# Moving DMA issues between queues and places, and running expert blocks two at a time, in a fused attention and expert layer

### Which function is being tuned?

```python
xn = layernorm(x)                              # x: 8 x 512 x 128
q, k, v = heads(xn @ w_q.T), heads(xn @ w_k.T), heads(xn @ w_v.T)   # 16 heads of 8
q, k = rotary(q) / sqrt(8), rotary(k)
scores = q @ k.T + einsum("bhqd,qkd->bhqk", q, rel)     # rel = rel_emb[clip(k - q, -32, 32) + 32]
attn = softmax(where(causal, scores, -1e18))
ctx = attn @ v + einsum("bhqk,qkd->bhqd", attn, rel)
a = merge(ctx) @ w_o.T

P = softmax(xn @ Wg)                           # 8 experts, top 2 kept
Pn = P * top2mask / (sum(P * top2mask) + 1e-9)
h = gelu(xn @ W1[e] + b1[e])                   # 128 -> 512, exact gelu
y = sum_e (h @ W2[e] + b2[e]) * Pn[e]          # 512 -> 128
return x + a + y
```

### What was edited?

- w2 is issued at tile 58, not at tile 43 (where all scatters have been queued).
- Expert blocks come in bursts of two every five tiles, not of four every eleven. A row load (FX) and its transposition still cover four blocks.
- Gathers of y and the reads of z are issued nine tiles ahead of their sums (XG), and SP no longer waits for the sum right behind them. The last element's reload and sum come after the last tile.
- The zero stores into xg_d go from SP, behind the prologue, to ScalarE's queue, at its start. The stores of xnT_d go from SP to ScalarE's queue.
- Moments of the layer norm are taken for all chunks early, and GpSimd computes the reciprocal deviations in three groups (1, 3 and 4 chunks) in place of eight.
- The scratch windows are stored between other x loads (after chunks 3 and 7, not 1 and 2), and the loads of unit 1 and of xnT for batch element 1 are issued before the prologue's last four chunks.

```diff
-FFN_AT, FFN_STEP = 3 * NK + 6, 11
-XC_AT, XC_STEP = 12 * NK + 6, 12
+FFN_AT, FFN_STEP = 3 * NK + 6, 5
+XC_AT, XC_STEP = 12 * NK + 4, 12
+BS = 2
...
     def burst_start(q):
+        n = BS * q
         if held:
             its.append(("D", held.pop()))
-        its.append(("FR", q))
-        its.extend([("M", f"h{n}") for n in range(4 * q, min(4 * q + 3, NBLK))])
+        if n % 4 == 0:
+            its.append(("FR", n // 4))
+        its.extend([("M", f"h{i}") for i in range(n, min(n + min(BS, 3), NBLK))])
 
     def burst(q):
-        n = 4 * q
+        n = BS * q
         order = [("D", "h", 0), ("M", "y", 0), ("D", "h", 1), ("M", "h", 3), ("D", "h", 2), ("M", "y", 1), ("D", "y", 0), ("D", "h", 3),
                  ("M", "y", 2), ("D", "y", 1), ("M", "fT", 1), ("M", "y", 3), ("D", "fT", 1), ("D", "y", 2), ("D", "y", 3)]
         for what, head, i in order:
             if head == "fT":
-                if q + 1 < NQ:
-                    its.append((what, f"fT{q + 1}"))
-            elif n + i < NBLK:
+                if (n + BS) % 4 == 0 and (n + BS) // 4 < NQ:
+                    its.append((what, f"fT{(n + BS) // 4}"))
+            elif i < BS and n + i < NBLK:
                 its.append((what, f"{head}{n + i}"))
                 if what == "D" and head == "y" and n + i + NW < NBLK:
                     its.append(("FL", n + i + NW))
 
-    its.extend([("L", 0), ("M", "xT0"), ("D", "xT0"), ("GT", 0)])
+    its.extend([("LA", 0), ("LP", 0, 1), ("LB", 0), ("M", "xT0"), ("D", "xT0"), ("GT", 0)])
     both("k0", "ks0")
-    its.append(("SK", 0))
-    its.append(("L", 1))
+    its.extend([("SK", 0), ("LA", 1), ("LA", 2), ("LA", 3)])
+    its.extend([("M", "v0"), ("D", "v0")])
     both("q0", "qs0")
-    its.append(("SQ", 0))
-    its.append(("L", 2))
-    both("v0")
+    its.extend([("SQ", 0), ("LP", 1, 4)])
+    its.extend([("LA", 4), ("LA", 5), ("LA", 6), ("LA", 7), ("LP", 4, 8)])
     both("qr0", "qr1", "qr2", "qr3")
     its.extend([("SB", 0), ("LS", 0), ("LS", 1), ("LS", 2), ("VZ", 0), ("VZ", 1)])
     for c in range(1, B):
-        its.extend(([("L", c)] if c > 2 else []) + [("M", f"xT{c}"), ("D", f"xT{c}"), ("GT", c)])
-    its.extend([("LS", 3), ("LS", 4), ("LS", 5), ("LX", 1), ("Z",)])
+        its.extend([("LB", c), ("M", f"xT{c}"), ("D", f"xT{c}"), ("GT", c)])
+        if c == 3:
+            its.extend([("LX", 1), ("LS", 3), ("LS", 4), ("LS", 5)])
     route = {1: 0, 3: 1, 5: 2, 7: 3, 9: 4, 11: 5}
     bursts = {}
-    for q in range(NQ):
+    for q in range((NBLK + BS - 1) // BS):
         p = FFN_AT + FFN_STEP * q
-        bursts[p + (p % NK == 10)] = q
+        bursts[p + (p % NK == 14)] = q
...
+        if p == 58:
+            its.append(("W2",))
         if p == 60:
             its.extend([("FX", 0)] + [("FL", i) for i in range(NW)])
             both("fT0")
             its.append(("FX", 1))
-        if p - 6 in bursts and bursts[p - 6] + 2 < NQ:
-            its.append(("FX", bursts[p - 6] + 2))
+        if p - 4 in bursts and BS * bursts[p - 4] % 4 == 4 - BS and (BS * bursts[p - 4]) // 4 + 2 < NQ:
+            its.append(("FX", (BS * bursts[p - 4]) // 4 + 2))
         if p >= XC_AT and (p - XC_AT) % XC_STEP == 0 and (p - XC_AT) // XC_STEP < B:
-            b = (p - XC_AT) // XC_STEP
-            its.extend(([("XB", b)] if b == B - 1 else []) + [("XC", b)])
+            its.append(("XG", (p - XC_AT) // XC_STEP))
+        if p - 9 >= XC_AT and (p - 9 - XC_AT) % XC_STEP == 0 and (p - 9 - XC_AT) // XC_STEP < B - 1:
+            its.append(("XC", (p - 9 - XC_AT) // XC_STEP))
         if p not in bursts:
             step()
-    its.extend([("RS", U - 1), ("BD", U - 1), ("RV", U - 1)])
+    its.extend([("XB", B - 1), ("XC", B - 1), ("RS", U - 1), ("BD", U - 1), ("RV", U - 1)])
...
-                elif x_[0] == "SC" and x_[1] == NT - 1:
+                elif x_[0] == "W2":
                     sp.wait_ge(scattered, 16 * 2 * NT)
                     sp.wait_ge(m_filled[turns[f"xT{B - 1}"] % NM], turns[f"xT{B - 1}"] // NM + 1)
                     sp.dma_start(w2_s[:, :], w2).then_inc(w2_in, 16)
-                elif x_[0] == "Z":
-                    sp.wait_ge(zero_ready, 1)
-                    for i in range(NZ):
-                        sp.dma_start(xg_d.rearrange("(p r) d -> p (r d)", p=128)[:, 1024 * i:1024 * i + 1024],
-                                     band[:, :, :].rearrange("p r g -> p (r g)")).then_inc(zeroed, 16)
                 elif x_[0] == "D":
                     head, n = split(x_[1])
-                    if head == "xT" and n > 0:
-                        sp.wait_ge(gT_ready, n + 1)
-                        sp.dma_start(xnT_d[n], stage[n]).then_inc(xnT_out[n], 16)
-                    elif head == "o":
+                    if head == "o":
...
-                elif x_[0] == "XC" and x_[1] < B - 1:
+                elif x_[0] == "XG" and x_[1] < B - 1:
                     b = x_[1]
                     if b < 3:
                         sp.wait_ge(y_out, 16 * NQ)
                     after(sp, out_done, 16 * (b - 2))
                     sp.wait_ge(z_out, 16 * (b + 1))
                     sp.dma_start(zb[b % 3], z_d[b].rearrange("p (t d) -> p t d", t=NI)).then_inc(zb_in[b % 3], 16)
+                elif x_[0] == "XC" and x_[1] < B - 1:
+                    b = x_[1]
                     sp.wait_ge(zchain, 8 * (b + 1))
                     sp.dma_start(out_v[b], zb[b % 3]).then_inc(out_done, 16)
...
-                if x_[0] == "L":
-                    c = x_[1]
-                    pool.wait_ge(var_ready, c + 1)
-                    nc.gpsimd.tensor_tensor(ve_s[:, :], mv_s[:, :, 1], eps_s[:, :], ALU.add).then_inc(lchain, 1)
-                    pool.wait_ge(lchain, c + 1)
-                    nc.gpsimd.tensor_tensor(rstd_s[:, :], ve_s[:, :], half_s[:, :], ALU.pow).then_inc(rstd_ready, 1)
-                    if c == 0:
-                        nc.gpsimd.memset(band[:, :, :], 0.0).then_inc(zero_ready, 1)
-                        pool.wait_ge(zero_ready, 1)
-                        nc.gpsimd.memset(P[0][:, 0:C], 0.0)
-                        nc.gpsimd.memset(P[0][:, WQ[0]:WQ[0] + C], 0.0).then_inc(pool_set, 1)
+                if x_[0] == "LP":
+                    c0, c1 = x_[1:]
+                    t0, t1 = NI * c0, NI * c1
+                    pool.wait_ge(var_ready, c1)
+                    nc.gpsimd.tensor_tensor(ve_s[:, t0:t1], mv_s[:, t0:t1, 1], eps_s[:, t0:t1], ALU.add).then_inc(lchain, 1)
+                    pool.wait_ge(lchain, 1 if c1 == 1 else 2 if c1 == 4 else 3)
+                    nc.gpsimd.tensor_tensor(rstd_s[:, t0:t1], ve_s[:, t0:t1], half_s[:, t0:t1], ALU.pow).then_inc(rstd_ready, c1 - c0)
...
+            act.wait_ge(zero_ready, 1)
+            for i in range(NZ):
+                nc.scalar.dma_start(xg_d.rearrange("(p r) d -> p (r d)", p=128)[:, 1024 * i:1024 * i + 1024],
+                                    band[:, :, :].rearrange("p r g -> p (r g)")).then_inc(zeroed, 16)
...
                         act.wait_ge(gT_ready, n + 1)
                         act.sem_inc(drained(name), 1)
+                        if n > 0:
+                            nc.scalar.dma_start(xnT_d[n], stage[n]).then_inc(xnT_out[n], 16)
...
-            def layer_norm(c):
+            def moments(c):
                 dve.wait_ge(x_in[c], 16)
-                if c:
-                    dve.wait_ge(rstd_ready, c)
+                after(dve, var_ready, c)
                 for t in range(NI):
                     last = nc.vector.bn_stats(st_s[:, t, :], x_s[c][:, t, :])
                 last.then_inc(stats, 1)
                 dve.wait_ge(stats, c + 1)
                 for t in range(NI):
-                    last = nc.vector.bn_aggr(mv_s[:, t, :], st_s[:, t, :])
+                    last = nc.vector.bn_aggr(mv_s[:, NI * c + t, :], st_s[:, t, :])
                 last.then_inc(var_ready, 1)
                 if c == 0:
                     dve.wait_ge(rel_in, 16 * len(rel_loads))
@@ -651,11 +656,13 @@
                     nc.vector.tensor_tensor(relq_s[:, :], relq_s[:, :], relq0_s, ALU.subtract).then_inc(rel_ready, 1)
                     dve.wait_ge(rel_ready, 2)
                     nc.vector.memset(qr_s[:, :, :, JG:JP], 0.0).then_inc(rel_ready, 1)
+
+            def layer_norm(c):
                 dve.wait_ge(rstd_ready, c + 1)
                 dve.wait_ge(var_ready, c + 1)
                 for t in range(NI):
-                    last = nc.vector.tensor_scalar(xn_all[:, NI * c + t, :], x_s[c][:, t, :], mv_s[:, t, 0:1], rstd_s[:, t:t + 1],
-                                                   ALU.subtract, ALU.mult)
+                    n = NI * c + t
+                    last = nc.vector.tensor_scalar(xn_all[:, n, :], x_s[c][:, t, :], mv_s[:, n, 0:1], rstd_s[:, n:n + 1], ALU.subtract, ALU.mult)
```

More of the change, by code:

```diff
@@ L153, in schedule @@
                 due.extend([(p + 8, ("SK", b)), (p + 18, ("SQ", b)), (p + 20, ("SB", b))])
-        if k == 9 and u:
+        if k == 12 and u:
```

(26 more changed lines are left out.)

### What did one profiled run look like?

How to read it: one execution, slowest core, us unless ns; L and a number is a source line. 1 busy time by engine, 2 the same in 40 slices (tenths; PEclk the granted TensorE clock), 3 DMA queues, 4 the chain that set the end, 5 groups by cost and what they waited for, 6 DMA issues and landing times. The chain is left out here.

```text
span 944.8 us, 25582 instructions
## 1 busy us (share of the span) xinstructions
PE 633.5 (67%) x10380; PEld 447.6 (47%) x10380; DVE 522.6 (55%) x1199; ACT 445.1 (47%) x1410; POOL 327.2 (35%) x321
## 2 busy tenths in 40 slices
PE   4474477115888797887858778788887574546454
PEld 2352344002666476665746547566574353234232
DVE  2355877014765665554555565565558746666773
ACT  0221255012667476665556646666575434333340
POOL 2721477734221442124221243213503354343420
PEclk9756697657899899798998999999997786666676
DMA  8479157157497676584677667785667546756422
GB/s 243 134 178 279 54 153 177 47 143 184 112 213 155 175 189 181 149 186 104 153 192 146 164 146 172 198 186 133 172 156 150 125 120 160 157 118 157 111 66 45
DMA packets 206532, 143.61 MB, mean 152 GB/s; under 512 B 142992, under 2 KB 181008, under 8 KB 204112
## 3 DMA queue, kind: packets, MB, share of 16 engines
q1 hardware_dynamic: 196640, 110.17, 49.0%
q0 software_dynamic: 9776, 31.81, 12.0%
HBM read 90.82 MB, written 53.28 MB: 153 GB/s over the span
## 5 line engine op out<-in xcount | busy, mean ns | idle before, releaser
L631 ACT ACTIVATE P<-S,nmax 128x160 f32<-128x160 f32 (+15 forms) x512 | 246.2, 486 | 352.4 <-DVE nmax L761 189.4
L954 PE MATMUL S<-kst,qst 72*32 72x32 bf16 (+15 forms) x2048 | 150.5, 316 | 162.2 <-ACT P L631 158.6
L782 DVE STREAM_TRANSPOSE PT<-P 128x320 f32<-128x320 f32 (+11 forms) x384 | 207.7, 541 | 50.0 <-ACT P L631 47.6
L962 PE MATMUL S<-bias_s,id_s 128*32 128x64 f32 (+1 forms) x3072 | 192.5, 328 | 2.4 <-issue 2.3
L954 PEld LDWEIGHTS S<-kst,qst 72*32 72x32 bf16 x2048 | 56.4, 102 | 268.4 <-ACT P L631 214.2
L761 DVE TENSOR_REDUCE nmax<-S 128x1 f32<-128x288 f32 (+7 forms) x256 | 140.5, 549 | 60.0 <-PE S L962 57.6
L555 POOL DMA_INDIRECT ffn<-in_w1x,widx x71 | 67.6, 952 | 256.4 <-DVE ffn L839 248.8
L962 PEld LDWEIGHTS S<-bias_s,id_s 128*32 128x32 f32 x3072 | 105.8, 123 | 17.8 <-issue 7.6
L610 ACT ACTIVATE ffn<-M,ffn 128x128 f32<-128x128 f32 x284 | 80.9, 368 | 44.1 <-PE M L935 39.7
L631 ACT ACTIVATION_READ_ACCUMULATOR P<-S,nmax 128x1 f32 x512 | 100.5, 196 | 0.0
L935 PE MATMUL M<-w_s,ffn 128*128 x568 | 76.9, 284 | 24.0 <-ACTq L613 23.9
(11 more groups left out here) (122 smaller groups left out, 635.4 us busy)
## 6 DMA issues: line engine op xcount, KB each, us to landing
bias_s<-bias_d SPq DMA_DIRECT2D x64, 264.0 KB, 6.2
near_d<-P SPq DMA_DIRECT2D x128, 128.0 KB
qst<-part_q SPq DMA_DIRECT2D x48, 192.0 KB
kst<-part_k SPq DMA_DIRECT2D x48, 192.0 KB
bias_d<-qr_s SPq DMA_DIRECT2D x16, 528.0 KB
band<-near_d SPq DMA_DIRECT2D x64, 128.0 KB
xg_d<-band SPq DMA_DIRECT2D x9, 512.0 KB, 14.2
ffn<-xg_d SPq DMA_DIRECT2D x18, 256.0 KB, 6.4
```

What stands on the lines that cost most here:

```text
L631: ins = nc.scalar.activation(P[Q % 2][:, base:base + n], S[s % NS][:, 256 * o:256 * o + n], ACT.Exp, bias=nmax[:, s % NS, g:g + 1], accum_ ...
L782: nc.vector.transpose(dst, src).then_inc(t_done, 1)
L954: mm(m[C * a:C * a + C, 256 * o:256 * o + n], qst[i][0:KS, 2 * a + g, C * j:C * j + C], kst[i][0:KS, 2 * a + g, 0:n], start=(o == 0), stop ...
L962: last = mm(dst, id_s[:, C * a:C * a + C], near, start=False, stop=True, skip_group_check=True)
```

### How long did it take before?

| what | value |
|---|---|
| runs | 948.71 us median of three (940.54 to 950.84) |
| profiled execution | 946.61 us, span 944.8 us |
| mean granted TensorE clock | 0.823 |
| PE / DVE / ACT / POOL busy | 67% / 55% / 47% / 35% of the span |
| DMA queues | hardware 49.0%, software 12.0% of 16 engines |
| first score tile, last exponential | 65.25 us, 923.44 us |
| w2 issued by SP | 199.77 us |
| first transposition of gathered rows (L929, behind tile 60) | 232.0 us |
| first gather of y rows (L564) | 710.6 us |
| in the chain that ended last: reload of x for the last sum | 4.38 us from 911.25 us, then 8 sums in 2.19 us, next tile's maximum at 917.85 us |
| in the same chain: last band loads, then transposition of the band | 3.76 us from 928.10 us; 1.26 us from 931.88 us |

### Faster or slower?

New time over old: 0.916, so faster.

The changed kernel takes 866.55 us (median of four runs, 864.54 to 868.48), the kernel before 946.13 us in the same session. The ratio is 0.916 (95% interval 0.910 to 0.922): 79.6 us, or 8.4%, faster.

What follows compares the result with a forecast made beforehand. The prediction held that no single engine bounds the kernel; three stretches carry most of the change. Its sum was 948.7 - 21 - 9 + 10 - 35 = 893.7 us, predicted as 894 us, range 868 to 924.

Steps and rivals of the forecast that it cites:

- Reads of z and gathers: Final sums: VectorE's waits of 25.9 us for z and 9.6 us for gathered rows nearly vanish when issued nine tiles ahead, -35 us.
- w2: Stretch up to block 0: with w2 at tile 58, 15 to 17 tiles run inside ScalarE's idle time, -21 us.
- Prologue: Start of the kernel: zero stores leave the 13.4 us wait for xnT, batched variances drop VectorE-GpSimd round trips, -9 us.
- the delay of the x loads: Prologue: the early zero stores may delay the x loads instead; they cost 10 us in the slower case.
- Expert bursts: Expert blocks: 36 more table loads but fewer waits, +5 us, and 5 for twice as many pipeline refills, +10 us.
- Last sum: Behind the last tile: removing a 6.6 us stall offsets about +5 us for reloading x and 8 sums, so 0.
- the granted clock: Final sums: the tensor clock may rise as VectorE's waits vanish; no separate size was given.

### Why the prediction missed: the direction was right, the size too small

The prediction was 894 us, 868 to 924. Measured were 866.55 us, just below the range. The step that failed is a term that the sum put at nothing without a reason: the new positions of the band's transposition, the relative product and the row sums, worth 19 us. The +10 us for the expert bursts did not show either. By the tile starts of the traces (us, minus is won):

```
stretch                              predicted   measured
up to tile 78 (prologue and w2)         -30        -19.8
tiles 78 to 292 (expert blocks)         +10        -15.2
tiles 292 to 383 (final sums)           -35        -49.3
behind the last tile                      0         +3.5
```

**The main cause.** The gain of 79.6 us is in the main waiting removed in four places. Each was put back alone in the changed kernel. With the reads of z issued at their sums, and not nine tiles ahead of them, it took 36.2 us more; with the band's transposition one tile ahead of TensorE's product and not two, and all three items early in the unit, 19.0 us more; with the gathers of y at their sums 12.4 us more; with the load of w2 at tile 43 and not 58 11.7 us more. That they sum to 79.3 us is luck. Taken as ratios to the kernel before in the same session they are 0.039, 0.021, 0.016 and 0.014, in sum 0.091 where the gain is 0.084, and the interval of the changed kernel alone is 0.012 wide. From tile 292 to 383 the first three cost 40.1, 7.5 and 15.8 us in their traces, 63.4 together, where the change won 49.3: they overlap. So each of the four is shown to matter, but how the gain splits between them is not. Bursts of two instead of four count for nothing: with bursts of four put back alone the kernel took 863.7 us.

**The term that was left out (19 us).** The prediction had no term for moving the band's transposition from position 9 to 12 of a unit, and the relative product and row sums from 10 to 14. Before, TensorE stood idle ahead of that product 30 times, 91.3 us with weight loads and products counted together; after, 12 times and 24.8 us. With positions 9 and 10 put back the kernel took 885.6 us. It fell 11.3 us behind the changed kernel by tile 292 and 7.5 us more by tile 383, so the term explains 11.3 of the 15.2 us won beside the expert blocks; the other 3.9 us stay open. With 8 and 10 the kernel took 869.6 us, so what counts is the distance of two tiles between VectorE's transposition and TensorE's use of it. One tile ahead in a common list is not enough here: in the trace before, VectorE did the maximum and the transposition of a score tile first, ended the band's transposition at 378.31 us, and TensorE began the product at 378.37 us after 1.84 us of idle time, with the next scores behind it in its order.

**Reads of z and gathers (predicted -35, right for the waits that it named).** The prediction summed two direct waits of VectorE, 25.9 us for z and 9.6 us for gathered rows. From tile 294 to 383 the time fell by 49.2 us, and VectorE's own account of them is complete. Those 35.5 us are gone in full. Its waits for the spread row sums fell from 12.3 to 3.1 us and those for scores from 15.1 to 10.0; 5.3 us of work and waiting left the stretch with the last sum and other small pieces; 5.9 us of waits for exponentials are new. With the band's items at 9 and 10 again, the waits for row sums were 10.2 us, so most of that part belongs to the term left out. A direct wait is no fixed size, though: with the reads of z alone put back, VectorE waited 43.5 us for z, not 25.9. Why is not shown.

**w2 (predicted -21, nearly right).** The first transposition of gathered rows came at 212.7 us instead of 232.0, 19.3 us earlier; 18.7 us were won between tiles 43 and 58. With w2 at tile 43 again the kernel lost 11.7 us by the medians and 16.1 us in its trace. The reasoning that the scatters still set the moment of resumption held, though not through w2: after the change VectorE waited 29.8 us for GpSimd's vz, which stands behind the scatters in its queue, and SP issued w2 at about the same moment (197.9 us).

**Prologue (predicted -9, too large).** The first tile came 9.0 us later: nine zero stores held ScalarE's queue for 11.6 us, and its first copy started 10.4 us later though TensorE had delivered at 13.1 us as before. By tile 43 the gain was 1.4 us. The prediction named the delay of the x loads as the risk, not the issuing engine itself. That the stores cause the delay is read from the traces; no run isolated it.

**Expert bursts (predicted +10, the size wrong).** The arithmetic of a burst was near: 9.9 us for a pause with four blocks (9.5 predicted) and 5.4 us for one with two (4.9 predicted). The 36 added table loads and the vanished waits for TensorE nearly cancel. What missed is the step from a pause of ScalarE to the kernel's time: the pauses grew by 17 us in sum, and the kernel with bursts of four again was only 2.9 us faster, less than the intervals resolve. The pauses aren't dead time: in the kernel after, TensorE was busy for 140.3 and VectorE for 75.1 of the 195.2 us; in the kernel before, for 146.7 and 48.0 of 178.4 us. The added pauses hold work of VectorE that before was done between them. That this is why the 17 us don't show is argued from the traces; no run isolated it.

The Trainium skill, "ScalarE: Activation LUTs", section "What ACT_TABLE_LOAD costs", gives about 1283 ns for a load. By that the trace agrees (1283 ns, 72 times). The same section adds a drain of about 1380 ns to each switch. The trace differs: the last gelu of a burst ends at 338.26 us, the load runs from 338.36 to 339.64 us, and the exponential starts at 339.66 us. No such drain appears on either side of it, and the trace decides.

**Last sum (predicted 0).** The stretch behind the last tile became 3.5 us longer: VectorE waited 7.4 us for x and then summed for 2.2 us ahead of the row sums and the band's transposition. The prediction put +5 us on a load of 4.4 us and sums of 2.2 to 2.8 us, which add to 6.6 to 7.2.

### What carries over to other kernels?

When engines share one ordered list, price the distance between producer and consumer for every item that a diff moves, the small ones too: here moving one VectorE operation by a single tile was worth 16 us (885.6 against 869.6), more than the place of the w2 load. A DMA read that is issued where it is used can stop the whole pipeline, here VectorE for 6.8, ScalarE for 9.3 and TensorE for 7.8 us at one sum; issue it as early as its buffer allows. Parts put back one at a time need not sum to the gain. And a pause of one engine is not time lost until it is shown that the others stand still in it.

### What was not expected of the hardware?

Nine stores of 512 KB issued back to back held ScalarE's queue for 11.64 us here; the same nine on SP before, at 71 us, took 4.84 us to issue. On a computing engine such a hold is compute time. What sets its length is not shown: the DMA engines were as busy in both stretches (share 1.01 and 1.06), and on SP the next issue behind the nine took 8.13 us.

TensorE's clock was lower behind such small waits. Two stretches, before (the relative product and the spreading of the row sums behind an idle TensorE) and after (the same two items): us, busy time of PE, PEld, DVE, ACT, POOL, granted clock, DMA share, GB/s.

```profile
376.00:378.30 2.30, 0.53 (x12) 0.23 (x12) 2.30 (x5) 0.99 (x4) 0.00 (x0) 0.91 0.50 114
378.30:379.40 1.10, 1.03 (x9) 0.22 (x9) 0.78 (x3) 0.62 (x2) 0.00 (x0) 0.50 0.46 160
379.40:381.50 2.10, 2.10 (x10) 0.60 (x10) 0.00 (x0) 0.00 (x1) 0.00 (x0) 0.50 0.72 206
```

```profile
370.00:374.20 4.20, 3.08 (x36) 2.46 (x24) 1.97 (x5) 3.88 (x11) 0.94 (x1) 1.00 0.34 82
374.20:374.90 0.70, 0.70 (x10) 0.26 (x9) 0.48 (x1) 0.70 (x3) 0.43 (x1) 1.00 0.61 59
374.90:376.00 1.10, 1.10 (x6) 0.34 (x10) 0.75 (x2) 0.26 (x3) 0.51 (x1) 1.00 0.75 122
```

Before, TensorE worked 0.53 of the 2.3 us ahead of the product and then ran both items at a granted clock of 0.50, the 1.2 GHz level: the spreading of the row sums took 2.08 us. After, it worked 3.08 of the 4.2 us ahead and ran them at 1.00, the 2.4 GHz level, where the same matmuls took 1.13 us. Over all 128 products the median fell from 634 to 403 ns. The kernel with positions 9 and 10 put back shows 631 ns and the one with 8 and 10 shows 403 ns, so the single tile of distance moves the clock of this item too. There the gap ahead of such an item costs twice. Over the stretch of the final sums (tiles 294 to 383) the granted clock rose from 0.70 to 0.86, as the prediction had thought possible. The Trainium skill, "TensorE: Matmul & The Clock Gate", "What's actually happening", also has two clock levels with the lower one after idleness; by that the trace agrees.
